# Finer steps and a new static order for a four-layer graph-attention kernel

**Trace summary.** One profiled execution on the slowest core, in us unless ns is written; L12 is line 12 of the kernel. 1 busy time (PEld: TensorE's weight loads), 2 busy tenths in 40 slices (PEclk: granted clock), 3 DMA queues, 4 the chain that ended last, 5 costly groups with the idle time before them and its releaser, 6 DMA issues.

```text
span 4208.1 us, 78701 instructions
## 1 busy us (share of the span) xinstructions
PE 3984.2 (95%) x32868; PEld 2119.6 (50%) x32868; DVE 3210.8 (76%) x6281; ACT 2121.9 (50%) x3297; POOL 408.2 (10%) x465
## 2 busy tenths in 40 slices
PE   5799999999999999999999999999999999999997
PEld 2455555455555455554555554555554555554553
DVE  5677778877777877777877777877778877788854
ACT  3444555544555544555544555544555544555532
POOL 0001111101111101110100110100110100110100
PEclk9899999999999999999999999999999999999998
DMA  3011111111111111111111111112111111111000
GB/s 105 24 44 51 56 36 51 34 53 52 56 36 51 31 54 54 56 36 51 31 52 56 56 36 51 31 51 56 56 31 56 31 51 56 56 31 46 21 31 31
DMA packets 212386, 195.15 MB, mean 46 GB/s; under 512 B 144448, under 2 KB 179008, under 8 KB 203584
## 3 DMA queue, kind: packets, MB, share of 16 engines
q1 hardware_dynamic: 212032, 190.12, 15.1%
HBM read 138.95 MB, written 17.56 MB: 37 GB/s over the span
## 4 chain that ended last, share of the span: by engine, by line
PE 76%; DVE 17%; ACT 4%; issue 2%; DMA 1%; SPq 0%; POOL 0%; POOLq 0%; ACTq 0%; DVEq 0%
PE M L438 11%; PE M L451 11%; DVE PG L1035 7%; PE S L539 6%; PE M L506 6%; PE O L490 6%; PE M L462 6%; PE O L555 6%; PE O L385 5%; PE S L372 4%; PE M L517 3%; PE O L495 3%; DVE PP L917 3%; PE M L596 3%; PE O L397 2%; PE M L428 2%
## 5 line engine op out<-in xcount | busy, mean ns | idle before, releaser
L639 ACT ACTIVATE PP<-S,reach 128x1024 f32<-128x1024 f32 x512 | 542.8, 1111 | 321.6 <-PE S L372 182.9
L1035 DVE SCALAR_TENSOR_TENSOR PG<-g,tcg,mT 128x512 f32<-128x512 f32 x1024 | 691.1, 742 | 12.8 <-DMA g<-t_rows 11.5
L917 DVE TENSOR_TENSOR PP<-PP,mT 128x1024 f32<-128x1024 f32 x512 | 599.6, 1218 | 22.1 <-ACT PP L639 22.1
L490 PE MATMUL O<-PG,V 128*32 128x512 f32 x4096 | 550.8, 601 | 13.8 <-DVE PG L1035 11.9
L438 PE MATMUL M<-hT,W 128*128 128x512 f32 x1024 | 461.0, 604 | 3.1 <-ACT hT L674 2.8
L451 PE MATMUL M<-W,H 128*128 128x256 f32 x2048 | 459.7, 378 | 0.0
L451 PEld LDWEIGHTS M<-W,H 128*128 128x128 f32 x2048 | 377.2, 189 | 71.7 <-issue 10.6
L1146 POOL TENSOR_SCALAR ve<-mv 128x4 f32<-128x4 f32 x192 | 98.7, 514 | 3186.1 <-DVE mv L875 3186.1
L372 PE MATMUL S<-hT 32*128 32x512 f32 x2048 | 296.6, 649 | 45.7 <-ACT PP L639 37.7
L495 PEld LDWEIGHTS O<-PG,Gp 128*32 128x32 f32 x8192 | 257.4, 110 | 140.2 <-issue 135.0
L438 PEld LDWEIGHTS M<-hT,W 128*128 128x128 f32 x1024 | 191.0, 191 | 252.4 <-issue 223.7
(11 more groups left out here) (134 smaller groups left out, 5594.7 us busy)
## 6 DMA issues: line engine op xcount, KB each, us to landing
g<-t_rows SPq DMA_DIRECT2D x64, 1024.0 KB, 4.6
adj<-adj_in SPq DMA_DIRECT2D x32, 1024.0 KB, 5.7
x<-x_in SPq DMA_DIRECT2D x32, 512.0 KB, 3.8
z<-t_rows SPq DMA_DIRECT2D x64, 256.0 KB, 3.9
out<-x SPq DMA_DIRECT2D x32, 512.0 KB, 2.9
W<-w_in SPq DMA_DIRECT2D x1, 3072.0 KB, 12.5
mT<-z SPq DMA_TRANSPOSE x128, 2.5
m<-V SPq DMA_TRANSPOSE x128, 2.5
```

Source lines behind the costliest of these rows:

```text
L490: e.matmul(k.O[0][r:r + 32, :], s.V[:, jt, 64 * hh + 32 * v:64 * hh + 32 * v + 32], p[:, u, :], start=(jt == 0), stop=(jt == NT - 1))
L639: e.activation(p[:, 2 * pair:2 * pair + 2, :], k.S[:, 2 * pair:2 * pair + 2, :], ACT.Exp, bias=k.reach[:, 7:8], scale=SC0).then_inc(k.e0.s ...
L917: e.tensor_tensor(p[:, 2 * pair:2 * pair + 2, :], p[:, 2 * pair:2 * pair + 2, :], s.mT[:, jt:jt + 1, :].to_broadcast([128, 2, N]), ALU.mul ...
L1035: e.scalar_tensor_tensor(out=p[:, u, :], in0=s.T[hh], scalar=s.tcg[:, 1, hh, jt:jt + 1], in1=s.mT[:, jt, :], op0=ALU.max, op1=ALU.mult).th ...
```

**Starting point.**

| | before |
|---|---|
| median of 3 runs | 4204.97 us |
| the profiled execution's own time | 4209.86 us |
| its span | 4208.1 us |
| PE busy | 3984.2 us (95%) |
| VectorE busy | 3210.8 us (76%) |
| ScalarE busy | 2121.9 us (50%) |
| GpSimd busy | 408.2 us (10%) |
| granted TensorE clock, mean | 0.99 |
| chain that ended last | PE 76%, DVE 17%, ACT 4%, issue 2% |

**Computes.**

```python
# layer 0: h is normalised again (y); 8 heads of 32 share one projection-free q = k = v
scores = einsum('bhqd,bhkd->bhqk', y, y) / sqrt(32)
o = einsum('bhqk,bhkd->bhqd', softmax(where(adj > 0, scores, -inf)), y)
h1 = h + o
L0 = h1 + gelu(layer_norm(h1) @ W1 + b1) @ W2 + b2
# layers 1 and 2: 4 heads of 64, graph attention
g = h @ W;  e = leaky_relu(src(g)[:, :, None] + dst(g)[:, None, :], 0.2)
L12 = einsum('bijh,bjhd->bihd', softmax(where(adj > 0, e, -big)), g)
# layer 3: 4 heads of 64, dot-product attention
q, k, v = h @ Wq + bq, h @ Wk + bk, h @ Wv + bv
a = softmax(where(adj | eye, q k^T / sqrt(64), min))
L3 = relu((a v) @ Wo + bo)
```

**Change tried.** Steps that held two or more pieces become several steps that can be placed on their own, each with its own hand-over: `gpv` becomes `gpv(c, i)` for one tile of source nodes and `gden(c)` for the sums; layer 3's `sc3` and `pv3` take one tile each; ScalarE's and VectorE's halves of layer 0's exponentials, masks and additions (`ex0`, `mk0`, `pa0`) and VectorE's `gw` and `sh3` are split likewise; the copies of the sums (`sum0`, `gsum`, `sum3`) leave the copies of the products. Layer 3's value products are done as four matmuls of 32 columns of values instead of two of 64. The five lists get another order and other lags. What is computed stays the same. The steps of TensorE:

```diff
     def gpv(self, b, L, c, i):
...
-        for u in range(4):
-            jt, hh = 2 * jp + u // 2, 2 * pr + u % 2
+        jt = 2 * jp + i
+        for h in range(2):
+            u, hh = 2 * i + h, 2 * pr + h
             self.wait_ge(*k.gm[L].at(b, 4 * c + u))
             for v in range(2):
...
+    def gden(self, b, L, c):
...
+        self.wait_ge(*k.gm[L].at(b, 4 * c + 3))
         for t in range(NT):
             for u in range(4):
...
     def pv3(self, b, c, ju):
...
-        for ju in range(2):
-            jt = 2 * jp + ju
-            self.wait_ge(*k.m3.at(b, 2 * c + ju))
-            for h in range(2):
-                m = e.matmul(k.O[0][64 * h:64 * h + 64, :], s.V[:, jt, 128 * pr + 64 * h:128 * pr + 64 * h + 64],
-                             p[:, 2 * ju + h, :], start=(jt == 0), stop=(jt == NT - 1))
+        self.wait_ge(*k.m3.at(b, 2 * c + ju))
+        for h in range(2):
+            for v in range(2):
+                r = 64 * h + 32 * v
+                m = e.matmul(k.O[0][r:r + 32, :], s.V[:, jt, 128 * pr + r:128 * pr + r + 32], p[:, 2 * ju + h, :],
+                             start=(jt == 0), stop=(jt == NT - 1))
```

More of the change, by code:

```diff
@@ L101 @@
     spc=(1, 1, 3), goc=(2, 1, 3), god=(1, 1, 3), qka=4, vva=2, e3=8, oc3=2, od3=1, rdc=1,
-    qt=2, sc0=16, pv0=8, dn0=4, b2r=(4, 0, 3), tt=(2, 0, 4), w1=8, w2=4, pj=(4, 1, 3), srt=(1, 1, 3), gpv=(4, 1, 3), qk=4,
-    vp=2, sqm=4, sc3=8, pv3=4, dn3=2, den3=1, rd3=1, wo=2,
+    qt=2, sc0=16, pv0=8, dn0=4, b2r=(4, 0, 3), tt=(2, 0, 4), w1=8, w2=4, pj=(4, 1, 3), srt=(1, 1, 3), gpv=(12, 1, 3), qk=4,
+    vp=2, sqm=4, sc3=8, pv3=8, dn3=2, den3=1, rd3=1, wo=2,
     rs=(1, 0, 6), parg=(1, 1, 3),
@@ L315, in tbc, with gw, gpv, gden @@
     def tbc(self, b, L): pass
-    def gw(self, b, L, c): pass
-    def gpv(self, b, L, c): pass
+    def gw(self, b, L, c, i): pass
+    def gpv(self, b, L, c, i): pass
+    def gden(self, b, L, c): pass
     def gout(self, b, L, pr): pass
+    def gsum(self, b, L): pass
     def qk(self, b, i): pass
@@ L479, in gpv @@
         p = k.PG[jp]
-        if jp == 0:
+        if jp == 0 and i == 0:
             self.take("O0", k.goc[L].at(b, pr))
+        self.wait_ge(*k.gv[L].at(b, 0))
+        jt = 2 * jp + i
+        for h in range(2):
+            u, hh = 2 * i + h, 2 * pr + h
+            self.wait_ge(*k.gm[L].at(b, 4 * c + u))
+            for v in range(2):
+                r = 64 * h + 32 * v
+                m = e.matmul(k.O[0][r:r + 32, :], s.V[:, jt, 64 * hh + 32 * v:64 * hh + 32 * v + 32], p[:, u, :],
+                             start=(jt == 0), stop=(jt == NT - 1))
+        m.then_inc(k.gpv[L].sem, 1)
+    @step
+    def gden(self, b, L, c):
+        e, k = self.e, self.k
+        pr, jp = c // 2, c % 2
+        p = k.PG[jp]
         if c == 0:
             self.take("O1", k.god[L].at(b, 0))
-        self.wait_ge(*k.gv[L].at(b, 0))
-        for u in range(4):
-            jt, hh = 2 * jp + u // 2, 2 * pr + u % 2
[L487 to L491, removed]
+        self.wait_ge(*k.gm[L].at(b, 4 * c + 3))
         for t in range(NT):
@@ L529, in sc3, with pv3 @@
     @step
-    def sc3(self, b, c):
+    def sc3(self, b, c, ju):
+        e, k, s = self.e, self.k, self.k.of(b)
+        pr, jt = c // 2, 2 * (c % 2) + ju
+        self.wait_ge(*k.qka.at(b, 3))
+        self.take(f"S{ju}", k.e3.at(b, 2 * c + ju))
+        for h in range(2):
+            r = 64 * h
+            m = e.matmul(k.S[:, 2 * ju + h, :], s.kT[r:r + 64, pr, 128 * jt:128 * jt + 128], s.qT[r:r + 64, pr, :],
+                         start=True, stop=True)
+        m.then_inc(k.sc3.sem, 1)
+    @step
+    def pv3(self, b, c, ju):
         e, k, s = self.e, self.k, self.k.of(b)
         pr, jp = c // 2, c % 2
-        self.wait_ge(*k.qka.at(b, 3))
-        for ju in range(2):
-            jt = 2 * jp + ju
-            self.take(f"S{ju}", k.e3.at(b, 2 * c + ju))
-            for h in range(2):
[L538 to L547, removed]
+        p, jt = k.P[jp], 2 * jp + ju
         self.wait_ge(*k.vva.at(b, 1))
-        if jp == 0:
+        if jt == 0:
             self.take("O0", k.oc3.at(b, pr))
-        for ju in range(2):
-            jt = 2 * jp + ju
-            self.wait_ge(*k.m3.at(b, 2 * c + ju))
-            for h in range(2):
-                m = e.matmul(k.O[0][64 * h:64 * h + 64, :], s.V[:, jt, 128 * pr + 64 * h:128 * pr + 64 * h + 64],
-                             p[:, 2 * ju + h, :], start=(jt == 0), stop=(jt == NT - 1))
+        self.wait_ge(*k.m3.at(b, 2 * c + ju))
+        for h in range(2):
+            for v in range(2):
+                r = 64 * h + 32 * v
+                m = e.matmul(k.O[0][r:r + 32, :], s.V[:, jt, 128 * pr + r:128 * pr + r + 32], p[:, 2 * ju + h, :],
+                             start=(jt == 0), stop=(jt == NT - 1))
         m.then_inc(k.pv3.sem, 1)
@@ L630, in sc0, with ex0 @@
     @step
-    def sc0(self, b, c):
+    def ex0(self, b, c, pair):
         e, k, s = self.e, self.k, self.k.of(b)
         p = k.P[c % 2]
-        self.take(f"P{c % 2}", k.pv0.at(b, c))
-        self.take(f"P{c % 2} added", k.qa.at(b, 2 * (c // 2) + 1))
+        self.take(f"P{c % 2} {pair}", k.pv0.at(b, c))
+        self.take(f"P{c % 2} {pair} added", k.qa.at(b, 2 * (c // 2) + pair))
         self.wait_ge(k.reached, 1)
[L637 to L640, removed]
+        self.wait_ge(*k.sc0.at(b, 2 * c + pair))
+        e.activation(p[:, 2 * pair:2 * pair + 2, :], k.S[:, 2 * pair:2 * pair + 2, :], ACT.Exp,
+                     bias=k.reach[:, 7:8], scale=SC0).then_inc(k.e0.sem, 1)
     @step
@@ L744, in sc3 @@
         p = k.P[jp]
-        self.take(f"P{jp}", k.pv3.at(b, c))
-        self.take(f"P{jp} added", k.qa3.at(b, c))
+        self.take(f"P{jp} {ju}", k.pv3.at(b, 2 * c + ju))
+        self.take(f"P{jp} {ju} added", k.qa3.at(b, c))
         self.wait_ge(*k.sh3.at(b, 0))
[L748 to L751, removed]
+        self.wait_ge(*k.sc3.at(b, 2 * c + ju))
+        e.activation(p[:, 2 * ju:2 * ju + 2, :], k.S[:, 2 * ju:2 * ju + 2, :], ACT.Exp, bias=s.sh[:, 2 + pr:3 + pr],
+                     scale=SC3).then_inc(k.e3.sem, 1)
     @step
@@ L755, in out3, with sum3 @@
         e, k, s = self.e, self.k, self.k.of(b)
-        self.wait_ge(*k.pv3.at(b, 2 * pr + 1))
+        self.wait_ge(*k.pv3.at(b, 4 * pr + 3))
         e.copy(s.OT3[pr], k.O[0][:, :]).then_inc(k.oc3.sem, 1)
-        if pr:
-            self.wait_ge(*k.dn3.at(b, 1))
-            e.copy(s.DT3, k.O[1][:, 0:128]).then_inc(k.od3.sem, 1)
+    @step
+    def sum3(self, b):
+        e, k, s = self.e, self.k, self.k.of(b)
+        self.wait_ge(*k.dn3.at(b, 1))
+        e.copy(s.DT3, k.O[1][:, 0:128]).then_inc(k.od3.sem, 1)
     @step
@@ L914, in sc0, with pa0 @@
         self.wait_ge(*k.lm[0].at(b))
[L915 to L918, removed]
+        self.wait_ge(*k.e0.at(b, 2 * c + pair))
+        e.tensor_tensor(p[:, 2 * pair:2 * pair + 2, :], p[:, 2 * pair:2 * pair + 2, :],
+                        s.mT[:, jt:jt + 1, :].to_broadcast([128, 2, N]), ALU.mult).then_inc(k.m0.sem, 1)
     @step
-    def pa0(self, b, i):
+    def pa0(self, b, i, pair):
         e, k = self.e, self.k
[L923 to L927, removed]
+        self.take(f"Q{pair}", k.dn0.at(b, i))
+        self.wait_ge(*k.m0.at(b, 4 * i + 2 + pair))
+        u = slice(2 * pair, 2 * pair + 2)
+        e.tensor_tensor(k.Q[:, u, :], k.P[0][:, u, :], k.P[1][:, u, :], ALU.add).then_inc(k.qa.sem, 1)
     @step
@@ L1024, in gw @@
     @step
-    def gw(self, b, L, c):
+    def gw(self, b, L, c, i):
         e, k, s = self.e, self.k, self.k.of(b)
         pr, jp = c // 2, c % 2
-        p = k.PG[jp]
-        self.take(f"PG{jp}", k.gpv[L].at(b, c))
+        p, jt = k.PG[jp], 2 * jp + i
+        self.take(f"PG{jp}{i}", k.gpv[L].at(b, 3 * c + 2))
         self.wait_ge(*k.gtc[L].at(b, 0))
@@ L1072, in pa3 @@
         p = k.P[jp]
-        if jp == 0:
-            self.take("Q", k.dn3.at(b, pr))
+        self.take(f"Q{jp}", k.dn3.at(b, pr))
         self.wait_ge(*k.m3.at(b, 2 * c + 1))
@@ L1589, in gpsimd_program @@
-def gpsimd_program(do):
-    for it in range(1, NB + 4):
-        b1, b2, b3, b4 = it - 1, it - 2, it - 3, it - 4
-        do.gmax(b3, 1)
-        do.rs(b4, 5)
-        do.rs(b3, 4)
-        do.rs(b1, 0)
-        do.rs(b2, 2)
-        do.gmax(b3, 2)
-        do.rs(b1, 1)
-        do.rs(b2, 3)
-def sync_program(do):
-    for it in range(1, NB + 6):
-        b1, b2, b3, b4, b5, b6 = it - 1, it - 2, it - 3, it - 4, it - 5, it - 6
-        do.store(b6)
-        do.load(b2)
-        do.masks_t(b2, 0)
-        do.masks_t(b2, 1)
-        do.loada(b1)
-        do.trow(b4, 2)
-        do.tbc(b4, 2)
-        do.rrow(b5)
+    for it in range(3, NB + 6):
+        b3, b4, b5, b6 = it - 3, it - 4, it - 5, it - 6
+        do.pv3(b6, 2, 0)
+        do.dn3(b6, 0)
+        do.pv3(b6, 2, 1)
+        do.tt(b4, 0, 0)
+        do.tt(b4, 0, 1)
+        do.pv3(b6, 3, 0)
+        do.pv3(b6, 3, 1)
+        do.w1(b4, 0)
+        do.w1(b4, 1)
+        do.grow(b5, 2)
```

(408 more changed lines are left out.)

412 lines of the change are left out of this document (50 added, 362 removed).

**Outcome.** Change in run time: -2.8%.

| | before | after |
|---|---|---|
| median | 4205.05 us (4 runs) | 4089.9 us (4086.65 to 4090.69, 4 runs) |
| ratio after / before | | 0.9724, 95% interval 0.9707 to 0.9741 |
| the profiled execution's own time | 4209.86 us | 4089.18 us |
| its span | 4208.1 us | 4087.4 us |
| PE busy | 3984.2 us (95%) | 3930.4 us (96%) |

What follows compares the result with a forecast made beforehand. TensorE was taken to bound the kernel; 2.4 + 1.0 + 0.5 - 0.5 - 1.0 = 2.4 us an iteration, over 32 iterations 77 us, less a little for unseen waits, gave 4135 us, range 4085 to 4195 us.

Steps and rivals of the forecast that it cites:

- TensorE bounds the kernel, and its short waits are what can be won: Steady stretch: TensorE busy 2335.26 of 2400 us; eight short waits make 3.4 us idle an iteration, about 2.4 to go.
- In the new list other products stand in these places: TensorE's waits: gden ahead of rd3, gden and gpv before wo, gpv between wo, qt, b2r, sc0; about 2.4 us gained.
- The stall hidden in busy time: Layer 1's first gpv follows gw, 2.52 us against layer 2's 1.92; b2r between its tiles saves 1.0 us an iteration.
- More switches of form: Split steps on TensorE add switches between forms of matmul, costing 0.5 us an iteration.
- Four column tiles: Layer 3's pv3: two source tiles take 1.74 us as four columns, 1.87 as two; four pairs give 0.5 us.
- A new wait of 1.0 us at the transposes ahead of the MLP: At tt after layer 0's last b2r, about 7 us remain for residual, statistics, GpSimd and ScalarE's normalisation; 1.0 us charged.
- Filling and draining stay alike: Outside the steady stretch, the kernel's fill and drain were expected not to change.

**Why the prediction was right in its direction and too small.**

The kernel went from 4205.05 to 4089.9 us; 4135 us was predicted, with 4085 to 4195 as range, so the result lies only 5 us above the lower end. **The main cause is the new order of the five lists:** with the split steps and the four column tiles kept but all five lists in the old order the kernel took 4196.9 us, so about 106 of the 115 us came with the order. In the steady part an iteration of 126.64 us became one of 122.80 us. TensorE's and VectorE's moves had to go together where a pair of them was tested; how much each other move gave, those on ScalarE and GpSimd among them, was not tested.

- **TensorE bounds the kernel, and its short waits are what can be won: held.** It was idle 3.4 us an iteration before and 1.5 us after. In the typical iteration all eight waits of the kernel before are gone, 3.44 us, where about 2.4 us were expected to go; one of 0.55 us is new, at `grow`.
- **"In the new list other products stand in these places": right for the result, but not a reason by itself.** This step looked at TensorE's list alone. With the sums put between the transposes and rd3, and ahead of wo, in the old order and nothing else moved, the kernel took 4214.4 us instead of 4196.9: the late sums held back VectorE's next weights, these held back its copies out of a bank, and TensorE waited 0.95 us there. With one piece of VectorE's work moved behind those copies too, the kernel took 4174.7 us. The same piece moved back in the changed kernel cost 37 us (4127.2).
- **The stall hidden in busy time (1.0 us): there, but larger.** The rows named for it show 0.6 us (layer 1's first value products took 2.52 us, layer 2's 1.92), so the rest of the 1.0 us was a guess. Layer 1's value products and sums took 12.03 us before in one iteration, where layer 2's took 10.63 us, so the stall was 1.40 us. After, both take 11.19 us, as other work stands between the tiles of layer 1 while VectorE makes their weights.
- **More switches of form (0.5 us back): too small.** Layer 2's value products and sums, which had no stall before, went from 10.63 to 11.19 us, and layer 1's ended at the same 11.19 us, so by this reckoning the switches cost 0.56 us in each. Stall and switches together gained 0.28 us, where 1.0 - 0.5 was predicted: two misses that partly cancel.
- **Layer 0's stall: not foreseen.** Layer 0's products and sums took 0.65 us less. 0.4 us of it is one tile of value products, which took 1.40 us before from start to start (2052.90 to 2054.30), where every tile of the typical iteration after takes at most 1.06 us. The trace before shows what it waited for, VectorE's masks (start, length, records, idle before):

```profile
2050.91 2.36 DVE L917 TENSOR_TENSOR PP<-PP,mT 128x1024 f32<-128x1024 f32 x2
2052.90 1.47 PE L385 MATMUL O<-PP,V 128*32 128x512 f32 x8
2053.32 0.14 PEld L385 LDWEIGHTS O<-PP,V 128*32 128x32 f32 x4 [0.28 <-DVE PP L917]
```

- **Four column tiles (0.5 us an iteration): too large.** It was worth 0.33 us, and 9 to 11 us in all by the run that put two columns back (4100.7 us). The term took 1.74 us for two tiles from a place where the sums followed, matmuls of the same 32-column form. After the change, layer 3's one tile takes 0.88 us ahead of such sums and 0.98 us ahead of transposes, as the lines below show; 0.19 us is left in the products. Layer 3's sums gain 0.14 us more, which the prediction had not counted: with the products in their form there is no change of form between the two. The Trainium skill says on its page "TensorEngine Tiling (Array Packing)", in the section "Key Properties", that a change of the tiling mode drains TensorE; this trace agrees as far as it shows a cost, about 0.1 us at such a change.

  In PE's timeline of the changed kernel (start, length, records) L569 is layer 3's value products, L581 its sums, L435 transposes:

```profile
2029.37 1.06 PE L569 MATMUL O<-PP,V 128*32 128x512 f32 x8
2030.25 1.06 PE L581 MATMUL O<-Q,unit 128*32 128x128 f32 x32
2031.12 1.04 PE L569 MATMUL O<-PP,V 128*32 128x512 f32 x8
2032.10 1.09 PE L435 MATMUL M<-ident,V 128*128 128x128 f32 x8
```

- **A new wait of 1.0 us at the transposes ahead of the MLP: failed.** No wait stands there in the steady stretch. The chain through statistics, GpSimd and ScalarE was just short enough for the products in front of it: they took 6.7 us (2147.40 to 2154.10), and ScalarE's last normalised tile was done at 2154.13 us, when the transposes of the first ones had begun. A wait of 0.55 us appeared at the transpose `grow` instead, which now runs directly behind two tiles of value products and is reached before ScalarE's exponentials are done.
- **"Filling and draining stay alike": failed by 9 us.** The steady part is reached 12.2 us earlier, of which 8.2 us came already with the split steps in the old order, and the drain takes 2.8 us longer.
- **Iterations after are not all alike.** The shortest takes 121.99 us, the mean 122.80. In one of 124.26 us the broadcast of layer 1's row took 6.98 us where its median is 4.7, and TensorE waited 1.34 us for the weights made from it. Before, VectorE came to these weights 7.2 us after the broadcast was issued (2030.67 against 2023.45), after in the typical iteration 4.8 us after it (2084.33 against 2079.49), so a late one now counts. That all of the 0.8 us comes from late transfers is inferred from the trace and was not tested, nor why some are late.

So for the typical iteration 2.4 us were predicted and 4.63 us came: the waits gave 3.44 instead of 2.4, the new wait took 0.55 instead of 1.0, layers 1 and 2 gave 0.28 instead of 0.5, layer 3 gave 0.33 instead of 0.5, layer 0 gave 0.65 that was not counted, and 0.48 us are spread over other steps and were not traced to a cause. The longer iterations bring the mean down to 3.84 us, and the fill adds the rest. Errors in both directions thus stand behind a result inside the range.
